# Expert batches of the last layer sorted on the chip and run as fourteen equal-expert pairs with split weights

## The chip, the cores and the metric

The kernel runs on one core of a Trainium2 chip. The metric is the device time of one execution in microseconds (us); the kernel before takes 820.3 us (median of 3 runs, 820.11 to 820.77). TensorE (PE) does the matmuls, ScalarE (ACT) the activation functions and copies, VectorE (DVE) the elementwise work, GpSimd (POOL) a few copies, and SyncE (SP) issues the transfers (DMAs).

## The reference

32 batches of 128 rows x 128 features go through four layers, each added to the residual `x`.

```python
# layer 0: 8 experts and a shared one, every batch through all of them, weighted by gates (F = 512)
x = x + (1-sg) * sum_e fside[b,e] * ((silu(x@Wg[e]) * (x@Wu[e])) @ Wd[e]) + sg * ((silu(x@Sg) * (x@Su)) @ Sd)
# layer 1: gelu, 96 shared columns, 32 columns by the batch's expert (16 experts)
h = gelu(x @ fc1_w.T + fc1_b);  x = x + concat([h @ fc2_w.T + fc2_b, h @ experts_w[itok15[b]].T + experts_b[itok15[b]]])
# layer 2: one 128x128 matrix a batch, chosen by category (64 categories)
x = x + x @ W[itok63[b]] + b[itok63[b]]
# layer 3: a shared gated FFN and one expert's gated FFN a batch, expert itok_B_0_2[b] in 0..2
share  = (gelu(x @ sWi0) * (x @ sWi1)) @ sWo
expert = (gelu(x @ Wi0[e_b]) * (x @ Wi1[e_b])) @ Wo[e_b]
w = softmax(relu(concat([expert[:,0], share[:,0]]) @ g0) @ g1)      # one pair of weights a batch, from its row 0
x = x + expert * w[0] + share * w[1]
```

All of it is float32. In layer 3 a batch needs nothing of another batch, so the batches may be run in any order.

## The kernel before

**Layout.** The residual is held transposed in `xT` (128 features x 32 batches x 128 rows). A group is 4 batches, 512 columns; there are 8 groups, in 4 pairs of groups. A matmul takes a 128x128 weight tile and streams columns.

**Two kinds of matmul.** The large ones go by `three`: weights and values are each split into a high part (rounded to fp32r by a copy on ACT) and a low part (the rest, a subtraction on DVE), and three fp32r matmuls are added up: high x high, low x high, high x low. In the profile these are the lines L907, L908 and L909. The small ones, on 128 columns of one batch, use plain float32: the layer-3 experts (`expert_in`, L1039, and `expert_down`, L1064), `l1_down` (L981), `l2` (L990) and the gate (L1071, L1072, L1080). The profile records a plain float32 matmul of 128 columns as two MATMULs.

**Stages.** Layer 0 runs 9 rounds of 32 tiles (0 to about 593 us), one tile being 9 fp32r matmuls of 512 columns. Layers 1 and 2 run group by group (`l1_slot`, to about 648 us): fc1, then `l1_down` of the group before, then `l2` of the group before that. Layer 3 runs 8 slots, one a group. A slot of the first seven groups has 8 steps k:

- k even: `expert_in(g, j)` for batch j = k/2 (gate matrix into `psG0`, up matrix into `psU0`), then `expert_down` of the batch before into `psY1`;
- k odd: `shared_in` of chunk c (`psG1`, `psU1`, 512 columns), then `shared_down` of the chunk before into `psY0`.

For each k, ACT runs the gelu (`gelu`, L452) and DVE the product into `hid` (L779). Only the shared chunks are split: ACT `shared_hi` (L428), DVE `shared_lo` (L513). ACT takes the results out (`shared_out`, `expert_out`); DVE computes the gate weights of a pair of groups (`gate_columns` to `gate_weights`) during the next pair, and mixes expert, share and residual in 16 operations on 128 columns (`mix_shared`, L723, and `mix_expert`, L734). The last group has 12 steps, with its shared part in halves of 256 columns.

**Order.** Each engine's program is written out by hand; engines wait on semaphores that count finished operations. A waiting instruction holds all behind it on its engine. Expert weights (768 KB a batch) are loaded by SP from the expert's place in device memory, whose number SP reads from `idxs`; four buffers `eb(j)` hold them, and batch j of the next group is loaded when `e_done` says that the buffer is free. SP also loads the `wcat` matrices of layer 2 (`load_cat`, 4 x 64 KB a group, two groups ahead) and stores a group's output as one DMA.

Of the kernel before, what the change touches and what calls it, by code (L numbers as in the profile page):

```python
# [18 lines left out]
F32 = mybir.dt.float32  # L19
# [5 lines left out]
P = 128  # L25
B = 32
# [23 lines left out]
RBUF = RING_AT + 2 * FC * 2 * GT  # L50
LAST = NG - 1
LAST_RING = LAST % 4 - 1
HALF = P // 2
# [11 lines left out]
def build_kernel(nc, xt, fside, sgate, idx, wsets, fc1_t, fc1_b, fc2_t, ex_t, tab1, W2, b2,  # L65
                 w3, g0, g1, out):
    with ExitStack() as ctx:
# [27 lines left out]
        fc1T = sb("fc1T", [P, F])  # L95
        fc1b = sb("fc1b", [P, 4 * FC])
        exT = sb("exT", [P, E1, FC, PART])
# [9 lines left out]
        xs_hi = sb("xs_hi", [P, 2, GT], F32R)  # L107
        xs_lo = sb("xs_lo", [P, 2, GT], F32R)
        idxb = sb("idxb", [E2, 2, B], I32)
        idxf = sb("idxf", [E2, 2, B])  # L110
        row_id = sb("row_id", [E2, 1], I32)
        row_f = sb("row_f", [E2, 1])
        table1 = sb("table1", [E1, P])
# [15 lines left out]
        h1f = h1[:, :, :, :].rearrange("p a c n -> p (a c n)")  # L129
        esb = h1f[:, 2 * F:6 * F].rearrange("p (a j n) -> p a j n", a=2 * 2, j=GB)  # L130
# [12 lines left out]
        def shid(c, lo):  # L143

            return (xlo if lo else xhi)[:, c * GT:(c + 1) * GT]

# [35 lines left out]
        xshi, xslo = sem("xshi"), sem("xslo")  # L182
        g3, u3, gelu3, mul3 = sem("g3"), sem("u3"), sem("gelu3"), sem("mul3")
# [7 lines left out]
        TL0 = ROUNDS * TILES  # L191

# [4 lines left out]
        def _(sp):  # L197
# [19 lines left out]
            sp.dma_start(fc1T[:, :], fc1_t).then_inc(l1w_in, 16)  # L217
            sp.dma_start(w2[:, 0, 0, :, 0:SHARED], fc2_t).then_inc(l1w_in, 16)
            sp.dma_start(exT[:, :, :, :], ex_t).then_inc(l1w_in, 16)
            sp.dma_start(idxb[:, :, :], idx[0:2, :].partition_broadcast(E2)).then_inc(g_in, 16)  # L220
            sp.dma_start(table1[:, :], tab1).then_inc(g_in, 16)
            sp.dma_start(table2[:, :], b2).then_inc(g_in, 16)
            with nc.allow_non_contiguous_dma(reason="128 x 4 and 128 x 2 numbers"):
                sp.dma_start(fc1b[:, 0:FC], fc1_b).then_inc(g_in, 16)
                sp.dma_start(g1s[:, :], g1).then_inc(g_in, 16)
            sp.dma_start(g0s[:, :, :], g0).then_inc(g_in, 16)
# [5 lines left out]
            load_set(0, NE, 3 * (ROUNDS - 2))  # L232
            load_set(1, NE + 1, 3 * (ROUNDS - 1))

            def load_cat(b, half, j):
                n = sp.value_load(idxs[0:1, 1, b], min_val=0, max_val=E2 - 1)
# [3 lines left out]
            def load_expert(b, j, free):  # L240
                n = sp.value_load(idxs[0:1, 2, b], min_val=0, max_val=E3 - 1)
                if free is not None:
                    sp.wait_ge(e_done, free)
                sp.dma_start(eb(j), w3[bass.ds(n, 1)].rearrange("a p f -> (a p) f")).then_inc(eb_in[j], 16)

            sp.wait_ge(idx_in, 16)
            for half in range(2):
                for j in range(GB):
                    load_cat(bass.ds(half * GB + j, 1), half, j)

            for j in range(GB):
                if j == 0:
                    sp.wait_ge(wlo_done, 3 * (ROUNDS + 1))
                load_expert(bass.ds(j, 1), j, None)

            def load_cats(p, half):

                sp.wait_ge(l2_ready, 2 * p + half - 1)
                for j in range(GB):
                    load_cat(bass.ds(8 * p + (half * GB + j), 1), half, j)  # L260

            with sp.Fori(1, NPAIR) as p:
                for half in range(2):
                    load_cats(p, half)

            def load_experts(p, count):
                for i in range(count):
                    load_expert(bass.ds(8 * p + (GB + i), 1), i % GB, 8 * p + (i + 1))

            def finish_pair(p):  # L270
                for half in range(2):
                    sp.wait_ge(o_done, 2 * GB * p + GB * (half + 1))
# [963 lines left out]
```

## Time and profile before

| | |
|---|---|
| median of the runs | 820.3 us |
| profiled execution, its own time | 818.94 us |
| span of the profiled execution | 817.0 us |
| PE busy | 808.8 us (99%) |
| PEld (weight loads) busy | 689.8 us (84%) |
| DVE busy | 583.8 us (71%) |
| ACT busy | 440.5 us (54%) |
| POOL busy | 17.8 us (2%) |
| granted PE clock | 1.00 to 800 us, 0.98 from there to the end |

The profiled execution lies 1.94 us above its span and 1.4 us under the median. A row of the timeline gives start, duration, engine, line, what is written and read, a count where rows were merged, and in brackets the idle time before it and what ended it. PE records overlap: the time that a matmul takes of a stream is the distance between two starts, not the duration of one.

### The profile page before, as it was taken

To read this page: it belongs to the slowest core of one execution; us is meant where nothing else is said; L and a number is where in the kernel's file an instruction comes from. 1 tells how busy PE (TensorE), PEld (TensorE's weight loads), DVE (VectorE), ACT (ScalarE), POOL (GpSimd) and SP (SyncE) were. 2 spreads that over 40 slices of the span, in tenths; PEclk is the share of its full clock that TensorE was granted. 3 is DMA by queue.
4 is the path that set the end of the run, shared out by engine and by line. 5 is a ranking of instruction groups with operands and counts; after the bars stand their busy time and mean duration, and the time that the engine had idled before them with its cause. 6 is when DMAs were issued, how large, how long until landed. Compare 5 with 4: busy or idle time off the path is not lost. (4 is left out here: it accounts for less than half of the span.)

```text
span 817.0 us, 14140 instructions
## 1 busy us (share of the span) xinstructions
PE 808.8 (99%) x4158; PEld 689.8 (84%) x4158; DVE 583.8 (71%) x1216; ACT 440.5 (54%) x793; POOL 17.8 (2%) x47
## 2 busy tenths in 40 slices
PE   8999999999999999999999999999999999999997
PEld 7888888888888888888888888888889999999996
DVE  7987777777877787778777777778743354555666
ACT  6655555555655555555555555555564434444443
POOL 0300000000000000000000000001011000000000
PEclk9999999999999999999999999999999999999999
DMA  8001001001001001000100200000301134444541
GB/s 305 5 1 40 0 1 40 1 0 41 0 0 39 1 0 39 2 1 0 39 0 0 67 0 0 0 1 1 136 19 39 39 116 169 168 167 180 180 157 52
DMA packets 15329, 41.82 MB, mean 51 GB/s; under 512 B 2642, under 2 KB 7586, under 8 KB 15138
## 3 DMA queue, kind: packets, MB, share of 16 engines
q1 hardware_dynamic: 15122, 40.91, 14.2%
q14 instruction: 47, 0.39, 0.1%
q8 instruction: 16, 0.26, 0.1%
q10 hardware_dynamic: 144, 0.26, 0.1%
HBM read 39.07 MB, written 2.10 MB: 50 GB/s over the span
## 5 line engine op out<-in xcount | busy, mean ns | idle before, releaser
L343 ACT ACTIVATE act<-psG 128x512 f32<-128x512 f32 x288 | 172.2, 598 | 243.7 <-PE psG L909 243.7
L560 DVE TENSOR_TENSOR hid<-act,psU 128x512 f32<-128x512 f32 x288 | 197.8, 687 | 121.9 <-ACT act L343 115.6
L513 DVE TENSOR_TENSOR rbuf<-hid,rbuf 128x512 fp32r<-128x512 f32 x288 | 197.0, 684 | 0.0
L349 ACT ACTIVATE rbuf<-hid 128x512 fp32r<-128x512 f32 x288 | 179.5, 623 | 2.0 <-DVE hid L560 1.6
L907 PE MATMUL psY<-rbuf 128*128 128x512 f32 x288 | 112.1, 389 | 0.0
L909 PE MATMUL psY<-rbuf 128*128 128x512 f32 x288 | 112.0, 389 | 0.0
L908 PE MATMUL psY<-rbuf 128*128 128x512 f32 x288 | 112.0, 389 | 0.0
L907 PE MATMUL psG<-xhi,rbuf 128*128 128x512 f32 x287 | 111.9, 390 | 0.1
L908 PE MATMUL psG<-xhi,rbuf 128*128 128x512 f32 x287 | 111.7, 389 | 0.0
L907 PE MATMUL psU<-xhi,rbuf 128*128 128x512 f32 x287 | 111.7, 389 | 0.0
L909 PE MATMUL psG<-xlo,rbuf 128*128 128x512 f32 x287 | 111.7, 389 | 0.0
L908 PE MATMUL psU<-xhi,rbuf 128*128 128x512 f32 x287 | 111.7, 389 | 0.0
L909 PE MATMUL psU<-xlo,rbuf 128*128 128x512 f32 x287 | 111.7, 389 | 0.0
L541 DVE SCALAR_TENSOR_TENSOR xT<-psY,gates,xT 128x128 f32<-128x128 f32 x288 | 98.8, 345 | 2.3 <-PE psY L909 2.3
L452 ACT ACTIVATE act<-psG 128x512 f32<-128x512 f32 (+1 forms) x68 | 38.9, 572 | 94.4 <-PE psG L1039 52.1
L779 DVE TENSOR_TENSOR hid<-act,psU 128x512 f32<-128x512 f32 x56 | 38.5, 688 | 63.8 <-ACT act L452 34.7
L907 PEld LDWEIGHTS psY<-rbuf 128*128 128x128 f32 x288 | 54.1, 188 | 11.5 <-issue 0.4
L907 PEld LDWEIGHTS psG<-xhi,rbuf 128*128 128x128 f32 x287 | 53.9, 188 | 11.7 <-DVE rbuf L513 0.5
L909 PEld LDWEIGHTS psY<-rbuf 128*128 128x128 f32 x288 | 54.1, 188 | 11.2
L908 PEld LDWEIGHTS psY<-rbuf 128*128 128x128 f32 x288 | 54.1, 188 | 11.2
L908 PEld LDWEIGHTS psU<-xhi,rbuf 128*128 128x128 f32 x287 | 53.9, 188 | 11.2
L909 PEld LDWEIGHTS psG<-xlo,rbuf 128*128 128x128 f32 x287 | 53.9, 188 | 11.2
(139 smaller groups left out, 920.2 us busy)
## 6 DMA issues: line engine op xcount, KB each, us to landing
raw<-in_w SPq DMA_DIRECT2D x16, 768.0 KB, 4.3
ebuf<-in_w SPq DMA_DIRECT2D x16, 768.0 KB, 4.3
raw<-in_wsets SPq DMA_DIRECT2D x9, 768.0 KB, 4.3
wcat<-in_W SPq DMA_DIRECT2D x32, 64.0 KB, 1.7
xT<-in_xt SPq DMA_DIRECT2D x7, 256.0 KB, 5.6
out_x<-h SPq DMA_DIRECT2D x7, 256.0 KB, 5.4
exT<-in_ex_t SPq DMA_DIRECT2D x1, 1024.0 KB, 10.5
raw<-in_wsets SPq DMA_DIRECT2D x2, 256.0 KB, 3.8
```

Source lines behind the costliest of these rows:

```text
L343: sc.activation(act[:, c % 2, :], psG[c % 2][:, :], ACT.Silu).then_inc(silu_done, 1)
L349: sc.activation(ring((s - 1) // FC % 2, k, 0), hid[:, k, :], ACT.Copy).then_inc(hi_done, 1)
L452: sc.activation(act[:, k, 0:width], psG[k][:, 0:width], ACT.Gelu_apprx_tanh).then_inc(gelu3, 1)
L513: ve.tensor_tensor(dst, value, hi.bitcast(F32), ALU.subtract).then_inc(done, 1)
L541: ve.scalar_tensor_tensor(out=xb, in0=psY[s // FC % 2][:, c * P:(c + 1) * P], scalar=gates[:, bass.ds(T - 8, 1)], in1=xb, op0=ALU.mult, op ...
L560: ve.tensor_tensor(hid[:, c, :], act[:, c % 2, :], psU[c % 2][:, :], ALU.mult).then_inc(mul_done, 1)
L779: ve.tensor_tensor(hid[:, k % 4, :], act[:, k % 2, :], psU[k % 2][:, :], ALU.mult).then_inc(mul3, 1)
L907: pe.matmul(bank_, whi, mhi, start=start, stop=False)
L908: pe.matmul(bank_, wlo, mhi, start=False, stop=False)
L909: return pe.matmul(bank_, whi, mlo, start=False, stop=stop)
```

## The change

- **Sorting.** DVE computes from the 32 expert numbers a place for each batch (`pair_keys`, `positions`, `find_order`): each even and the next odd occurrence of one expert form a pair, pairs are ordered by their later batch, single ones come last. With three experts there are at least 14 pairs. Between these steps the keys go to device memory and come back spread over rows (5 small DMAs and one for the result `perm`, all of SP). It runs during `l1_slot`.
- **Gathering.** POOL copies the batches in sorted order into `xg` (`gather`), 4 copies a group; layer 3 reads `xg` instead of `xT`. Outputs are stored one batch at a time at the place that `perm` gives; the last two odd ones by ACT's queue.
- **Split weights.** During rounds 1 to 8 of layer 0 ACT and DVE split the expert matrices into high and low parts (`part_high`, `part_low`: 16 thirds of 128x512), and SP loads them in (4 x 1 MB) and stores the split in device memory (`w3_split`, 4 x 2 MB). ACT waits for the last store before it goes on to layer 1.
- **Pairs.** In the first seven groups `expert_in` and `expert_down` run on 256 columns by `three`, two of the four weight tiles a step; the values are split by `expert_hi` (ACT) and `expert_lo` (DVE). Four slots hold the split weights of a pair (1.5 MB each, `load_pair`), the shared splits move into `xhi` and `xlo`. The last group keeps the plain float32 path (`single_in`, `single_down`).
- **Order on ACT and DVE.** The high part of step k-1 now comes ahead of the gelu of step k, and the low part ahead of the product.
- **Mixing.** For the first two pairs of groups POOL multiplies by the gate weights (`scale`, 16 operations on 128 columns a pair), and DVE adds on 512 columns (`add_shared`, `add_expert`); after that as before.

```diff
@@ SP @@
-            with sp.Fori(1, NPAIR) as p:
-                load_set(0, 2 * p, 6 * p - 3)
-                load_set(1, 2 * p + 1, 6 * p)
+            def store_parts(n):
+                sp.wait_ge(part_lo, PART_THIRDS * (n + 1))
+                sp.dma_start(w3_split[:, 2 * PART_THIRDS * n * F:2 * PART_THIRDS * (n + 1) * F], h1f[:, :]) \
+                    .then_inc(part_out, 16)
+                sp.wait_ge(part_out, 16 * (n + 1))
...
+            for n in range(NPAIR - 1):
+                load_set(0, 2 * n + 4, 6 * n + 9)
+                load_set(1, 2 * n + 5, 6 * n + 12)
+                store_parts(n)
+                load_parts(n + 1)
...
+            def load_pair(q):
+                g, pr = q // 2, q % 2
+                n = sp.value_load(perm[0:1, 1, 2 * q:2 * q + 1], min_val=0, max_val=E3 - 1)
+                if g >= 2:
+                    sp.wait_ge(e_done, 4 * (g - 2) + 2 * (pr + 1))
...
+            to_rows(0, key_row, rank_of[:, 0:1], 1)
+            to_rows(1, pos_row, rank_of[:, 1:2], 2)
+            load_cats(2)
+            order_out()
+            load_pair(0)
+            load_cats(3)
+            load_pair(1)
+            load_cats(4)
+            load_pair(2)
+            load_cats(5)
+            load_pair(3)
+            load_cats(6)
+            load_cats(7)
...
@@ GpSimd @@
+            def gather(g):
+                pool.wait_ge(x3_done, min(4 * (g + 2), B))
...
+            pool.wait_ge(perm_in, 16)
+            pool.wait_ge(w2_ready, B)
+            for g in range(LAST):
+                gather(g)
+            scale(0)
+            gather(LAST)
+            scale(1)
@@ ScalarE @@
+                    if r > 0 and t in (13, 21):
+                        part_high(p, 2 * r - 2 + t // 16)
+            sc.wait_ge(part_out, 16 * NPAIR)
...
                 for k in range(8):
+                    if k % 2 == 1:
+                        expert_hi(g, k // 2)
+                    elif not first or k >= 2:
+                        shared_hi(*((g, k // 2 - 1) if k else (g - 1, FC - 1)))
                     gelu(8 * g + k)
-                    if k % 2 == 0 and (not first or k >= 2):
-                        shared_hi(*((g, k // 2 - 1) if k else (g - 1, FC - 1)))
@@ TensorE @@
-            def expert_in(g, j):
-                pe.wait_ge(eb_in[j], 16 * g + 16)
+            def expert_in(g, half, i):
+                slot_, cols = 2 * half + i // 2, slice(i // 2 * 2 * P, (i // 2 + 1) * 2 * P)
+                if i % 2 == 0:
+                    pe.wait_ge(pair_in[slot_], 8 * g + (16 - 8 * half))
+                for bank_, q, free, done in ((psG, 0, gelu3, g3), (psU, 1, mul3, u3)):
+                    reach(pe, free, 8 * g + (2 * i - 1))
+                    for n in range(2):
+                        c = 2 * (i % 2) + n
+                        mm = three(bank_[0][:, n * 2 * P:(n + 1) * 2 * P], pair_w(slot_, q, 0, c), pair_w(slot_, q, 1, c),
+                                   xs(half, 0)[:, cols], xs(half, 1)[:, cols], True, True)
+                    mm.then_inc(done, 1)
```

**TensorE, one even step of a layer-3 slot.** Before, one batch: `psG0` and `psU0` are written by 4 matmuls each and `psY1` by 4 for the batch before, all of 128 columns in plain float32 (`ebuf` is the expert's weights).

```order
L1039 MATMUL psG<-xT,ebuf 128x128 [waits gelu3,eb_in3]
L1039 MATMUL psG<-xT,ebuf 128x128 x3
L1039 MATMUL psU<-xT,ebuf 128x128 [waits mul3]
L1039 MATMUL psU<-xT,ebuf 128x128 x3
L1064 MATMUL psY<-hid,ebuf 128x128 [waits mul3]
L1064 MATMUL psY<-hid,ebuf 128x128 x3
L907 MATMUL psG<-xs_hi,rbuf 128x512 [waits gelu3]
```

The same step in the changed kernel, half of a pair (L1165 to L1167 are the three lines of `three`; the `psU` rows, left out, read as those of `psG`, with a wait for `mul3`):

```order
L1165 MATMUL psG<-xhi,rbuf 128x256 [waits gelu3]
L1166 MATMUL psG<-xhi,rbuf 128x256
L1167 MATMUL psG<-xlo,rbuf 128x256
L1165 MATMUL psG<-xhi,rbuf 128x256
L1166 MATMUL psG<-xhi,rbuf 128x256
L1167 MATMUL psG<-xlo,rbuf 128x256
...
L1165 MATMUL psY<-xhi,rbuf 128x256 [waits elo]
L1166 MATMUL psY<-xhi,rbuf 128x256
L1167 MATMUL psY<-xlo,rbuf 128x256
L1165 MATMUL psY<-xhi,rbuf 128x256
L1166 MATMUL psY<-xhi,rbuf 128x256
L1167 MATMUL psY<-xlo,rbuf 128x256
```

Twelve float32 matmuls of 128 columns have become eighteen fp32r matmuls of 256, and the down matmuls wait for the low part (`elo`) instead of the product (`mul3`). The shared step is the same in both.

**DVE, two steps of a layer-3 slot.** Before, one low part (L513) for every two products (L779), behind the product:

```order
L779 TENSOR_TENSOR hid<-act,psU 128x512 [waits e_done,u3,gelu3]
L765 REGISTER_ALU
L513 TENSOR_TENSOR xlo<-hid,xhi 128x512 [waits shi]
L771 REGISTER_ALU
L779 TENSOR_TENSOR hid<-act,psU 128x512 [waits slo,u3,gelu3]
L723 ISA
```

Changed, a low part (L677) ahead of every product (L1040), with the additions of the mix between them:

```order
L677 TENSOR_TENSOR xlo<-hid,xhi 128x512 [waits shi]
L1032 REGISTER_ALU
L1040 TENSOR_TENSOR hid<-act,psU 128x512 [waits elo,u3,gelu3]
L973 ISA
L975 ISA [waits o_done,scaled]
L975 TENSOR_TENSOR w<-w,xg 128x512
L1022 REGISTER_ALU
L677 TENSOR_TENSOR xlo<-hid,xhi 128x512 [waits ehi]
L1032 REGISTER_ALU
L1040 TENSOR_TENSOR hid<-act,psU 128x512 [waits slo,u3,gelu3]
```

Each product now stands behind the low part of the step before it, and that one waits for ACT's high part (`shi`, `ehi`).

## Rows read from the trace of the kernel before

**Rows 1.** The page, busy time of each engine

```profile
PE 808.8 (99%) x4158; PEld 689.8 (84%) x4158; DVE 583.8 (71%) x1216; ACT 440.5 (54%) x793; POOL 17.8 (2%) x47
```

**Rows 2.** Busy time by stretch: PE, PEld, DVE, ACT, POOL, clock, DMA, GB/s

```profile
700.00:720.00 20.00, 20.00 (x143) 18.41 (x142) 11.80 (x30) 8.47 (x17) 0.00 (x0) 1.00 0.47 164
```

**Rows 3.** Chain that ended last, layer 3: start, us, what

```profile
670.27 0.89 PE psG L1039 x8
...
698.91 0.89 PE psG L1039 x8
```

**Rows 4.** Timeline of PE, layer 0, the same matmul in two tiles

```profile
560.56 0.39 PE L907 MATMUL psY<-rbuf 128*128 128x512 f32 x1
...
562.60 0.39 PE L907 MATMUL psY<-rbuf 128*128 128x512 f32 x1
```

**Rows 5.** Timeline of PE, layer 3, one shared step

```profile
707.32 0.39 PE L908 MATMUL psG<-xs_hi,rbuf 128*128 128x512 f32 x1
...
708.95 0.39 PE L909 MATMUL psY<-xlo,rbuf 128*128 128x512 f32 x1
```

**Rows 6.** Timeline, last group: fp32r matmuls of 256 columns in a row

```profile
799.28 0.28 PE L907 MATMUL psU<-xs_hi,rbuf 128*128 128x256 f32 x1
799.28 0.19 PEld L908 LDWEIGHTS psU<-xs_hi,rbuf 128*128 128x128 f32 x1
...
799.85 0.28 PE L909 MATMUL psY<-xlo,rbuf 128*128 128x256 f32 x1
...
809.20 0.29 PE L907 MATMUL psG<-xs_hi,rbuf 128*128 128x256 f32 x1
...
810.13 0.28 PE L909 MATMUL psY<-xlo,rbuf 128*128 128x256 f32 x1
```

**Rows 7.** Timeline, last group: product, high part, low part, next product

```profile
806.81 0.42 DVE L844 TENSOR_TENSOR hid<-act,psU 128x256 f32<-128x256 f32 x1 [0.60 <-ACT act L452]
...
807.26 0.42 ACT L474 ACTIVATE xhi<-hid 128x256 fp32r<-128x256 f32 x1 [0.49 <-DVE hid L844]
...
807.71 0.42 DVE L513 TENSOR_TENSOR xlo<-hid,xhi 128x256 fp32r<-128x256 f32 x1 [0.41 <-ACT xhi L474]
...
808.05 0.41 DVE L844 TENSOR_TENSOR hid<-act,psU 128x256 f32<-128x256 f32 x1
```

**Rows 8.** Timeline of DVE and ACT, layer 3, with the gate's chain

```profile
706.45 0.69 DVE L779 TENSOR_TENSOR hid<-act,psU 128x512 f32<-128x512 f32 x1 [1.63 <-ACT act L452]
707.05 0.68 DVE L513 TENSOR_TENSOR xlo<-hid,xhi 128x512 fp32r<-128x512 f32 x1
...
709.70 0.17 DVE L693 TENSOR_SCALAR gden<-gtanh 128x16 f32<-128x16 f32 x1
...
710.63 0.18 DVE L708 TENSOR_TENSOR gw<-gexp,grec 128x16 f32<-128x16 f32 x1
710.85 0.62 ACT L428 ACTIVATE xhi<-hid 128x512 fp32r<-128x512 f32 x1
```

**Rows 9.** Timeline, layer 0, DVE with and without POOL at work

```profile
24.03 0.79 DVE L513 TENSOR_TENSOR rbuf<-hid,rbuf 128x512 fp32r<-128x512 f32 x1
24.23 3.37 POOL L306 COPY w<-exT 128x128 f32 x8
...
26.07 0.68 DVE L513 TENSOR_TENSOR rbuf<-hid,rbuf 128x512 fp32r<-128x512 f32 x1
```

**Rows 10.** Busy time by stretch (as rows 2), four expert loads in flight

```profile
588.00:589.00 1.00, 1.00 (x6) 0.84 (x5) 0.89 (x3) 0.36 (x1) 0.00 (x0) 1.00 1.01 418
```

**Rows 11.** Page, DMA issues: count, KB each, us from issue to landing

```profile
wcat<-in_W SPq DMA_DIRECT2D x32, 64.0 KB, 1.7
```

**Rows 12.** Timeline, layers 1 and 2: `add_l2` of two groups, and SP's loads

```profile
611.14 1.12 DVE L631 SCALAR_TENSOR_TENSOR xT<-psX,bias,xT 128x128 f32<-128x128 f32 x4
...
611.82 2.67 SPq L237 DMA_DIRECT2D wcat<-in_W  x3
...
618.37 1.12 DVE L631 SCALAR_TENSOR_TENSOR xT<-psX,bias,xT 128x128 f32<-128x128 f32 x4
```

More of the change, by code:

```diff
@@ L248, in _, with load_cats, hop_out, to_rows @@
                 for j in range(GB):
-                    load_cat(bass.ds(half * GB + j, 1), half, j)
-            for j in range(GB):
+                    load_cat(half * GB + j, half, j)
+            store_parts(NPAIR - 1)
+            def load_cats(g):
+                sp.wait_ge(l2_ready, g - 1)
+                for j in range(GB):
+                    load_cat(g * GB + j, g % 2, j)
+            def hop_out(dst, src):
+                sp.dma_start(dst, src).then_inc(hop, 16)
+            def to_rows(row, sorted_by, col, wanted):
+                sp.wait_ge(sort_ok, wanted)
+                with nc.allow_non_contiguous_dma(reason="32 numbers"):
+                    sp.dma_start(perm_f[row:row + 1, :].rearrange("o b -> b o"), col).then_inc(hop, 16)
+                sp.wait_ge(hop, 16 * (2 * row + 1))
+                sp.dma_start(sorted_by[:, :], perm_f[row:row + 1, :].rearrange("o b -> (o b)").partition_broadcast(B)) \
+                    .then_inc(hop, 16)
@@ L252, in _, with load_single @@
+            def load_single(j):
+                n = sp.value_load(perm[0:1, 1, 2 * PAIRS + j:2 * PAIRS + j + 1], min_val=0, max_val=E3 - 1)
                 if j == 0:
                     sp.wait_ge(wlo_done, 3 * (ROUNDS + 1))
-                load_expert(bass.ds(j, 1), j, None)
-            def load_cats(p, half):
-                sp.wait_ge(l2_ready, 2 * p + half - 1)
-                for j in range(GB):
[L260 to L272, printed above, removed]
-                    sp.dma_start(out[:, bass.ds(8 * p + half * GB, GB), :], osb[:, half, :, :]) \
-                        .then_inc(out_sem[half], 16)
-            load_experts(0, 2 * GB)
@@ new lines, in _ @@
+            load_cats(2)
[9 more added lines that the diff above has]
+            load_cats(7)
+            for j in range(GB):
+                load_single(j)
+            for g in range(2, LAST):
+                load_pair(2 * g)
+                if g in (4, 6):
+                    store_group(g - 4, g - 3)
+                load_pair(2 * g + 1)
+                if g in (4, 6):
+                    store_group(g - 3, g - 2)
@@ L770, in l3_slot @@
                     K = 8 * g + k
+                    if k % 2 == 1:
+                        expert_lo(g, k // 2)
+                    elif not first or k >= 2:
+                        shared_lo(*((g, k // 2 - 1) if k else (g - 1, FC - 1)))
                     ve.wait_ge(gelu3, K + 1)
@@ L779, in l3_slot @@
                     ve.tensor_tensor(hid[:, k % 4, :], act[:, k % 2, :], psU[k % 2][:, :], ALU.mult).then_inc(mul3, 1)
-                    if k % 2 == 0 and (not first or k >= 2):
-                        shared_lo(*((g, k // 2 - 1) if k else (g - 1, FC - 1)))
                     if first:
```

328 lines of the change are left out of this document (256 added, 72 removed).

## The prediction

> **What bounds the kernel now.** I read the page first: PE is busy 99% of the span, DVE 71%, ACT 54% [rows 1]. The stretches say the same of layer 3, which the change is about: of 20 us PE is busy 20.00, DVE 11.80, ACT 8.47, at a granted clock of 1.00 [rows 2]. So the time there is the sum of PE's matmuls, and what another engine or a load does counts only where PE has to wait for it. The chain of waits shows the beat: from one `psG` group of an expert to the same one six batches on it is 698.91 - 670.27 = 28.64 us, 4.77 us for one batch's expert step and one shared step [rows 3]. Of it the expert step has three groups (gate, up, down) of 0.89 us, 2.68 us, and the shared step 9 matmuls of 512 columns at (708.95 - 707.32)/7 = 0.233 us, 2.10 us [rows 5]. The sum, 4.78, is the beat.
>
> **Pairs on PE.** A pair of batches needs 3 x 4 weight tiles times three matmuls, 36 of 256 columns, where two batches took 48 records of plain float32, 2 x 2.68 = 5.36 us. The last group before already streams fp32r matmuls of 256 columns: 799.85 - 799.28 over 5 is 0.114 us apart, 810.13 - 809.20 over 8 is 0.116 [rows 6]. I take 0.115: 36 x 0.115 = 4.14 us a pair, 2.07 an even step, and the beat becomes 2.07 + 2.10 = 4.17 us, 0.61 less. Seven groups with four beats each: 28 x 0.61 = 17.1 us. Ends: at 0.116 it is 16.6; at 0.114, and with the shared matmuls at the 0.227 us of layer 0 ((562.60 - 560.56)/9, [rows 4]), where no plain float32 stands between them, the beat is 2.05 + 2.04 = 4.09 and the gain 19. The spacing in layer 3 is longer than in layer 0 for a reason that the trace does not show, so I keep 0.233 in the sum.
>
> **What takes the cover.** A step of PE is now 4.17/2 = 2.08 us, and DVE has a ring in it: product k, its high part on ACT, its low part on DVE, product k+1. The last group shows this ring on 256 columns: 806.81 product, 807.26 high, 807.71 low, 808.05 next product, so each hand-over between engines is 0.03 us behind an operation of 0.42, and the next DVE operation follows 0.34 after the start of one [rows 7]. On 512 columns the operations take 0.69 and 0.62, and DVE starts the next 0.60 after one [rows 8]: (0.69 + 0.03) + (0.62 + 0.03) + 0.60 = 1.97 us. That is under 2.08, by 0.11 us a step. What else DVE does in a step (an addition of the mix, the low part of the next values, 0.60 each) falls while ACT makes the high part: from 0.60 to 1.37 us behind the product's start DVE has nothing of the ring to do. Only the gate chain is longer, 710.63 + 0.18 - 709.70 = 1.11 us [rows 8]; it pushes the ring by 0.34 once in 16 steps, which win back 1.8. PE asks for a low part late: with `psU` of step k-1 ready at T, the low part is there at about T + 2.15 (0.10 + 0.72 + 0.65 + 0.68), and the down matmuls that read it stand behind a down, an in, a down and an in group, T + 4.2. So 2 us of lag are covered. ACT has a high part (0.62), a gelu (0.60) and at most one copy (0.6) in a step, 1.8 of 2.08. I cost all this at nothing; without the cover it is the first rival.
>
> **POOL.** It gathers 32 batches and scales 32 tiles of 128 columns. Eight copies of that width took 3.37 us beside a busy DVE, 0.42 each, and a DVE subtraction beside POOL took 0.79 against 0.68 us alone [rows 9]. One pair's 16 products are 6.7 us, some three steps, in which about six DVE operations take 0.11 longer: 0.7 us in 16 steps, with the 0.34 of the gate still under the 1.8. The first four products (1.7 us) are wanted three steps (6.2 us) after the gate weights begin. Below nothing it can't be; from above, all of it on the path for two pairs would be 2 us. The Trainium skill ("GPSIMD Engine Reference", section Specifications) states that POOL's SBUF interface is shared with VectorE and contends with instructions of two SBUF inputs, and the trace agrees (0.79 against 0.68 us). The low parts, which the change doubles, are of that kind, so this rule speaks against it; by the page alone no size follows, by the row the 0.7 us do.
>
> **Layer 0.** 16 high and 16 low parts of 0.6 to 0.7 us go to ACT and DVE in the middle of rounds of 32 tiles, two a round. A tile is 2.04 us [rows 4], DVE's own work in it 0.69 + 0.68 + 0.35 = 1.72, so a push of 0.69 is gone after two to three tiles. Zero. The loads and stores (4 x 1 and 4 x 2 MB) share nothing with PE: with DMA at 418 GB/s PE kept its six matmuls a us [rows 10]. New is ACT's wait for the last store. It is issued after tile 22, nine tiles (18 us) ahead of the end, and 2.1 MB at 418 GB/s are 5 us. Zero, unless a store runs at under 130 GB/s.
>
> **Layers 1 and 2.** The sort's 17 small DVE operations (about 0.2 us each) stand ahead of a low part needed more than a slot later. The six small transfers take about 1.7 us each by the nearest row [rows 11]; the order is then known near 624 us, and POOL can gather once its last column copy is done, near 640, before layer 3 starts near 648. SP's queue decides more: it now has `load_pair` ahead of each `load_cats`. A group takes 618.37 - 611.14 = 7.23 us [rows 12]; in it a pair (1.57 MB) and four matrices (0.26 MB) need 4.4 us at 418 GB/s. The tightest is group 3: pair 0 issued near 624 lands near 630, the matrices behind it near 631, wanted at 631.7. I cost it at 0 and keep 1 us for the upper end. From layer 3 on, a slot is loaded two groups (33 us) ahead.
>
> **End.** The last group is the same. SP must read the place of a batch after its wait and before the DMA: in the same kernel SP's first load starts 611.82 - 611.14 = 0.68 us after DVE, released by the same matmul, started [rows 12]. A plain wait would have cost about 0.1, so I add 0.6 us; 0 to 0.7 are the ends.
>
> **Sum.** -17.1 + 0.6 = -16.5 us. The profiled execution would go from 818.94 to 802.4 (span 817.0 to 800.5); it lies 1.4 us under the median, so the median goes from 820.3 to 803.8 us. Its own range: 801.2 (gain 19) to 806 (0.116, 1 us for the matrices, 1 us for POOL).
>
> **Rivals.**
> 1. *DVE's ring sets the beat.* For it: only 0.11 us of 2.08 is free, and register operations stand between the waits. Against: the hand-overs of 0.03 in rows 7. Were nothing beside the ring hidden, two groups would need 16 x 1.97 + 6 x 0.60 + 1.9 (the gate's operations) = 37.0 us on DVE against 33.4 + 0.8 (gate matmuls) = 34.2 on PE: 2.8 more, 3.5 times, 10 us. Time 813.8; with a third of it 807.
> 2. *Layer-2 matrices late.* At half the rate a group's loads need 8.8 us, 1.6 more than the 7.23; four times 1.6 makes 6.4 us: 810.2. Rows 10 speak against it.
> 3. *Weight loads bind (slower).* One load takes 0.19 us [rows 6]. If a 256-column matmul has to wait for its own load, a pair takes 36 x 0.19 = 6.84 us against 5.36 before: 14 x 1.48 = 20.7 us more than before, 841.6 with the end's 0.6. It decides from a spacing of 5.36/36 = 0.149 us on. Against it: in rows 6 the next load starts with the matmul and the spacing is 0.114. For it: those are runs of at most a dozen, with gaps between.
> 4. *The store holds layer 1.* At 60 GB/s it takes 35 us, 17 more than the cover, and eats the gain: 820.8.
>
> **Chances.** Forecast 0.78, rival 1 0.11, rival 2 (and small stalls together) 0.05, rival 3 0.04, rival 4 0.02. The likeliest is 803.8. With 800.8 to 810 at most 0.15 is left out: most of rival 1's upper half, rivals 3 and 4, and 0.03 below. A change under 0.2% (1.6 us) can't be told from none: faster 0.94, same 0.02, slower 0.04.
>
> **What would show it.** In layer 3 of the changed kernel: a beat of 4.17 us between `psG` groups of 256 columns; PE busy 20.0 in stretches of 20 us, and no idle time of PE on `elo` or `slo`; low part to product on DVE 0.60 apart, and product to product near 2.08 with some idle time released by PE (rival 1: none, and PE idle on `elo`). DVE's busy share there rises to 80% and more. Spacing of the 256-column matmuls 0.115 (rival 3: 0.15 or more), of the shared ones 0.233 or 0.227. PE idle on `wcat` between 624 and 660 us is rival 2, ACT idle at 593 us on a DMA is rival 4. The forecast is wrong in its main term if the beat is above 4.3 or below 4.0 us.

## The result, and the profile after

The changed kernel takes 811.3 us (median of 4 runs, 810.57 to 812.5) against 820.2 us (818.92 to 820.77) of the kernel before beside it: a ratio of 0.990, 95% interval 0.9887 to 0.991. That is 8.9 us faster, and 7.5 us slower than the 803.8 predicted; it lies 5.3 us above the forecast's own range (801.2 to 806) and 1.3 us above the wider one stated with the chances (800.8 to 810). The profiled execution took 811.76 us with a span of 809.8, so 7.2 us of span went where 16.5 were forecast.

The page of the changed kernel, busy time of each engine (answers to [rows 1]):

```profile
PE 796.4 (98%) x3990; PEld 677.9 (84%) x3990; DVE 611.0 (75%) x1260; ACT 465.7 (58%) x837; POOL 54.6 (7%) x112
```

Its busy time by stretch, columns as in [rows 2]: PE, PEld, DVE, ACT, POOL, granted clock, DMA share, GB/s.

```profile
632.00:635.00 3.00, 0.00 (x0) 0.00 (x0) 0.86 (x4) 0.00 (x0) 0.15 (x1) 1.00 0.94 368
636.00:637.00 1.00, 0.74 (x3) 0.75 (x4) 0.00 (x0) 0.00 (x0) 0.00 (x0) 0.50 0.64 246
700.00:720.00 20.00, 20.00 (x133) 18.35 (x133) 15.48 (x33) 12.40 (x24) 8.54 (x11) 1.00 0.23 82
```

The last row is nearly the forecast's picture: PE full in layer 3, with ACT at 62% and DVE at 77% (80% and more was forecast). The first is not: PE does nothing in these three microseconds of layer 2, and behind that the granted clock is at its lower level of 1.2 GHz. The timeline of PE in the changed kernel shows what it waits for (start, duration, line; in brackets the idle time before it):

```profile
636.26 2.07 PE L1248 MATMUL psX<-xT,wcat 128*128 x8 [4.57 <-DMA wcat<-in_W]
...
646.45 1.06 PE L1248 MATMUL psX<-xT,wcat 128*128 x8
...
654.49 0.36 PE L1165 MATMUL psG<-xhi,rbuf 128*128 128x256 f32 x1
...
726.95 0.28 PE L1165 MATMUL psG<-xhi,rbuf 128*128 128x256 f32 x1
...
729.10 0.40 PE L1165 MATMUL psG<-xhi,rbuf 128*128 128x512 f32 x1
...
731.17 0.28 PE L1165 MATMUL psG<-xhi,rbuf 128*128 128x256 f32 x1
...
779.37 1.05 PE L1310 MATMUL psG<-xg,raw 128*128 128x128 f32 x8
```

The same places in the kernel before, timeline of PE:

```profile
631.56 1.06 PE L990 MATMUL psX<-xT,wcat 128*128 x8
...
646.89 1.06 PE L1039 MATMUL psG<-xT,raw 128*128 128x128 f32 x8
...
787.35 1.05 PE L1039 MATMUL psG<-xT,raw 128*128 128x128 f32 x8
```

These starts divide the difference of the spans:

| stretch | before | after | difference |
|---|---|---|---|
| start to the first expert group of layer 3 | 646.89 | 654.49 | +7.6 |
| the first seven groups of layer 3 | 140.46 | 124.88 | -15.6 |
| last group and end | 29.65 | 30.43 | +0.8 |
| span | 817.0 | 809.8 | -7.2 |

The first line breaks up further. The layer-2 group that stood at 631.56 comes at 636.26, 4.7 us late, and what follows it is 2.9 us later still: behind it the matmuls of 512 columns run 0.43 us apart until 642.5 (the chain of waits has them at 638.33, 638.76, 639.18 and so on), instead of 0.23. That is the lower clock. Layers 0 and 1 stand where they stood, to 0.03 us, up to the group at 624.31.

Why the matrices are late is in SP's timeline (start of the issues, the time that they take, line):

```profile
602.01 0.32 SPq L329 DMA_DIRECT2D perm_f<-rank_of  x1
...
615.70 3.69 SPq L307 DMA_DIRECT2D wcat<-in_W  x4
619.80 0.34 SPq L338 DMA_DIRECT2D perm_i<-found_i  x1
625.46 0.28 SPq L340 DMA_DIRECT2D perm<-perm_i  x1
628.80 0.38 SPq L352 DMA_DIRECT2D rbuf<-w_split  x1
629.96 3.67 SPq L307 DMA_DIRECT2D wcat<-in_W  x4
```

and in the DMA view of the same kernel (count, KB each, us from issue to landing; answers to [rows 11]):

```profile
wcat<-in_W SPq DMA_DIRECT2D x32, 64.0 KB, 2.7
perm_f<-rank_of SPq DMA_DIRECT2D x2, 0.1 KB, 3.2
key_row<-perm_f SPq DMA_DIRECT2D x1, 4.0 KB, 3.9
pos_row<-perm_f SPq DMA_DIRECT2D x1, 4.0 KB, 4.1
perm_i<-found_i SPq DMA_DIRECT2D x1, 0.2 KB, 5.6
```

The six transfers of the sort were costed at 1.7 us each, the time of a 64 KB matrix. The first five took 3.3, 3.9, 3.0, 4.1 and 5.6 us (the view gives 3.2 for the middle of the first and the third), so none was as fast as the matrix, though all are far smaller. The sixth was issued at 625.46, and the first pair 3.3 us behind it. So the order was known at about 628 us and not at 624.

Not every transfer counts, as DVE's timeline shows:

```profile
611.11 0.22 DVE L877 TENSOR_SCALAR same<-key_row,rank_of 32x32 f32<-32x32 f32 x1
...
618.80 0.23 DVE L884 TENSOR_SCALAR at_pos<-pos_row,row_f 32x32 f32<-32x32 f32 x1 [0.38 <-DMA pos_row<-perm_f]
```

The row of keys had landed at 609.2 (605.31 + 3.9), and DVE came to it at 611.11, behind other work of its program; for the second row it waited 0.38 us. So the first four transfers delayed the chain by 0.4 us only. The fifth, `perm_i`, took 3.9 us more than its price, and nothing covered it; the sixth and the read behind it account for the rest of the 4.8 us.

SP waits for the order ahead of everything else, `load_cats(3)` among it. The four issues of `load_cats(3)` start 1.1 us apart ((3.67 - 0.34)/3, one issue taking 0.34; [rows 12] had nearly that already, 2.67 us for three), the last at 633.29, and it lands 2.73 us later, at 636.02. PE's group wanted the matrices at 631.7. From the issue of the first pair to the start of this group it is 636.26 - 628.80 = 7.46 us, so a pair issued at 624 would have given 631.5: the slack was 0.2 us, and 4.8 late less 0.2 is the wait of 4.57.

### The profile page after: what moved, and what is told of

Its sections match the earlier page's. It is cut to its first block, busy times and chain, and to the rows that moved or that the text cites. A ratio compares the mean times of both kernels' runs of the same rounds, so it can differ in the third digit from the quotient of the medians.

```text
span 809.8 us, 14109 instructions
## 1 busy us (share of the span) xinstructions
PE 796.4 (98%) x3990; PEld 677.9 (84%) x3990; DVE 611.0 (75%) x1260; ACT 465.7 (58%) x837; POOL 54.6 (7%) x112
## 4 chain that ended last, share of the span: by engine, by line
PE 94%; DMA 3%; DVE 1%; SPq 1%; issue 0%; ACT 0%; DVEq 0%
PE psG L1165 10%; PE psG L1166 10%; PE psG L1167 10%; PE psU L1165 10%; PE psU L1166 10%; PE psU L1167 10%; PE psY L1165 10%; PE psY L1166 10%; PE psY L1167 10%; PE psY L1239 2%; PE psX L1248 1%; DMA perm_i<-found_i 1%; DMA pos_row<-perm_f 1%; DMA raw<-in_wsets 0%; PE psG L1310 0%
## 5 line engine op out<-in xcount | busy, mean ns | idle before, releaser
L724 DVE TENSOR_TENSOR hid<-act,psU 128x512 f32<-128x512 f32 x288 | 197.8, 687 | 113.9 <-ACT act L486 112.6
L677 DVE TENSOR_TENSOR rbuf<-hid,rbuf 128x512 fp32r<-128x512 f32 x288 | 197.4, 685 | 0.0
L1165 PE MATMUL psG<-xhi,rbuf 128*128 128x512 f32 (+1 forms) x379 | 142.1, 375 | 0.2 <-DVE rbuf L677 0.2
L1166 PE MATMUL psG<-xhi,rbuf 128*128 128x512 f32 (+1 forms) x379 | 140.9, 372 | 0.0
L1165 PE MATMUL psU<-xhi,rbuf 128*128 128x512 f32 (+1 forms) x379 | 140.8, 372 | 0.0
L1166 PE MATMUL psU<-xhi,rbuf 128*128 128x512 f32 (+1 forms) x379 | 140.8, 371 | 0.0
L1167 PE MATMUL psG<-xlo,rbuf 128*128 128x512 f32 (+1 forms) x379 | 140.7, 371 | 0.0
L1167 PE MATMUL psU<-xlo,rbuf 128*128 128x512 f32 (+1 forms) x379 | 140.7, 371 | 0.0
L1165 PE MATMUL psY<-rbuf 128*128 128x512 f32 x288 | 112.1, 389 | 0.0
L1167 PE MATMUL psY<-rbuf 128*128 128x512 f32 x288 | 112.0, 389 | 0.0
L1165 PEld LDWEIGHTS psG<-xhi,rbuf 128*128 128x128 f32 x379 | 71.4, 188 | 12.7 <-DVE rbuf L677 0.7
L1165 PEld LDWEIGHTS psU<-xhi,rbuf 128*128 128x128 f32 x379 | 71.4, 188 | 12.5
L1167 PEld LDWEIGHTS psU<-xlo,rbuf 128*128 128x128 f32 x379 | 71.4, 188 | 12.4
L1166 PEld LDWEIGHTS psU<-xhi,rbuf 128*128 128x128 f32 x379 | 71.4, 188 | 12.4
L1167 PEld LDWEIGHTS psG<-xlo,rbuf 128*128 128x128 f32 x379 | 71.3, 188 | 12.3
L1166 PEld LDWEIGHTS psG<-xhi,rbuf 128*128 128x128 f32 x379 | 71.4, 188 | 12.0
L1165 PEld LDWEIGHTS psY<-rbuf 128*128 128x128 f32 x288 | 54.1, 188 | 11.5 <-issue 0.2
L1167 PEld LDWEIGHTS psY<-rbuf 128*128 128x128 f32 x288 | 54.1, 188 | 11.2
```

The lines of the kernel that those rows point to most:

```text
L677: ve.tensor_tensor(dst, value, hi.bitcast(F32), ALU.subtract).then_inc(done, 1)
L724: ve.tensor_tensor(hid[:, c, :], act[:, c % 2, :], psU[c % 2][:, :], ALU.mult).then_inc(mul_done, 1)
L1165: pe.matmul(bank_, whi, mhi, start=start, stop=False)
L1166: pe.matmul(bank_, wlo, mhi, start=False, stop=False)
L1167: return pe.matmul(bank_, whi, mlo, start=False, stop=stop)
```

## Experiments

The theory is that the gap of 7.6 us is one wait with a consequence: SP held group 3's matrices behind the sort's transfers, and the idle PE lost its clock. The rivals: the loads together are too many bytes for the stretch, so the wait moves on when its place is changed; and, for the other 1.5 us missing, the DVE ring in layer 3 rather than PE's own spacing. In all comparisons the kernel before ran on the same chip (median 819.06 to 819.71).

### Matrices issued inside the sort's chain

```diff
                     sp.dma_start(perm_i.rearrange("a b -> b a"), found_i[:, :]).then_inc(hop, 16)
+                load_cats(3)
                 sp.wait_ge(hop, 16 * 5)
                 sp.dma_start(perm[0:1, :, :], ...).then_inc(perm_in, 16)
+                load_cats(4)
                 sp.wait_ge(perm_in, 16)
...
             load_pair(0)
-            load_cats(3)
             load_pair(1)
-            load_cats(4)
-            load_pair(2)
             load_cats(5)
-            load_pair(3)
+            load_pair(2)
             load_cats(6)
+            load_pair(3)
```

> The changed kernel, with the layer-2 matrices of groups 3 and 4 issued while the sort's last two small transfers are on their way, and pairs 0 and 1 together behind them; the later ones are issued before the pair load that stood ahead of them. Theory (the loss outside layer 3 is PE waiting for group 3's matrices, which stand on SP's queue behind the late order and behind pair 0, 4.57 us, and the slow clock behind that wait, 3.1 us): no wait at 631 us, l2 of group 4 starts near 638.8 instead of 646.45, time 811.3 - 7.7 = 603.6 + 200 = 803.6 us. Rival (the first pairs and the matrices together are too many bytes for layer 1's time, or the wait only moves to pair 0): PE waits 3 us or more at a later matrix or at the first pair, time 808 or more.

It took 804.8 us (5 runs, 804.08 to 805.51), ratio 0.982 (0.9806 to 0.9833): 6.4 us under the changed kernel (7.7 between the spans of the two profiles), 14.5 under the one before. Timelines of SP and PE, and the stretch at the end of layer 2 and the beginning of layer 3:

```profile
620.90 3.63 SPq L307 DMA_DIRECT2D wcat<-in_W  x4
627.03 0.28 SPq L341 DMA_DIRECT2D perm<-perm_i  x1
628.27 3.65 SPq L307 DMA_DIRECT2D wcat<-in_W  x4
```

```profile
646.84 0.36 PE L1165 MATMUL psG<-xhi,rbuf 128*128 128x256 f32 x1
...
771.72 1.05 PE L1310 MATMUL psG<-xg,raw 128*128 128x128 f32 x8
```

```profile
630.00:650.00 20.00, 20.00 (x152) 18.87 (x151) 8.01 (x27) 8.19 (x12) 6.44 (x22) 1.00 0.86 326
```

Layer 3 begins at 646.84, against 646.89 in the kernel before; the whole 7.6 us are gone, and the seven groups take the same 124.88 us (771.72 - 646.84). The same bytes go through in that stretch at 326 GB/s with no wait. So it was the place in SP's queue and not the rate.

### Group 3's matrices ahead of the first pair, both still behind the order

```diff
             order_out()
-            load_pair(0)
             load_cats(3)
+            load_pair(0)
             load_pair(1)
```

> Only load_pair(0) and load_cats(3) change places on SP. This splits the wait of 4.57 us into what the queue's order costs and what the lateness of the sorted order costs. Theory: group 3's matrices are issued from 628.8 to 632.2 and the last lands near 634, so PE waits 2.5 us instead of 4.57 and the clock does not fall: 811.3 - 2.1 - 3.1 = 806.1; if it falls all the same, 809.2. Rival (order on the queue alone is at fault): the wait goes altogether, 803.6. Rival (bytes): the wait moves on to group 4's matrices, 810 or more.

811.0 us (4 runs, 810.19 to 811.83), ratio 0.9898 (0.9883 to 0.9913): nothing gained over the changed kernel in the median, though layer 3 begins 1.7 us earlier in this profile (652.82). Timeline of PE:

```profile
634.68 1.15 PE L1248 MATMUL psX<-xT,wcat 128*128 x8 [2.93 <-DMA wcat<-in_W]
...
644.68 1.15 PE L1248 MATMUL psX<-xT,wcat 128*128 x8 [2.37 <-DMA wcat<-in_W]
```

The first wait falls from 4.57 to 2.93 us, and a second one comes, since group 4's matrices now stand behind two pairs. The stretch of the first:

```profile
632.00:636.00 4.00, 1.32 (x9) 1.24 (x10) 1.04 (x5) 0.00 (x0) 0.21 (x1) 1.00 0.46 116
```

The waits sum to 5.3 us, with the clock at 1.00, against 4.57 us and the lower clock behind them. The theory had the first wait and the clock right and missed the second wait; the rival that names the bytes had the place and the time of it (810 or more). It is right as far as the two pairs go that now stand in one stretch: group 4's matrices land 5.3 to 7.8 us after their issue. But in the experiment above the same bytes cost no wait, because `load_cats(3)` and `load_cats(4)` went ahead of the pairs. What holds everything is the moment at which SP gets the order.

### One transfer of the sort written in 32 pieces instead of 64

```diff
-        perm_i = nc.dram_tensor("perm_i", (2, B), I32, kind="Internal").ap()
+        perm_i = nc.dram_tensor("perm_i", (B, 2), I32, kind="Internal").ap()
...
-                    sp.dma_start(perm_i.rearrange("a b -> b a"), found_i[:, :]).then_inc(hop, 16)
+                    sp.dma_start(perm_i, found_i[:, :]).then_inc(hop, 16)
```

(`perm` and its readers are turned in the same way.)

> The changed kernel, with the found order written to device memory as 32 pieces of 8 bytes instead of 64 of 4 bytes in transposed order. Theory (the small transfers' time goes with the number of pieces: 3.2 us for 32, 5.6 for 64): this transfer takes 3.2 us, everything behind it on SP is 2.4 us earlier, PE waits 2.2 us; 811.3 - 2.4 = 808.9, and 805.8 if the clock then stays up. Rival (a small write to device memory takes as long whatever its pieces): no change, 811.3.

808.3 us (4 runs, 807.5 to 808.74), ratio 0.9859 (0.9844 to 0.9874), 3.0 us under the changed kernel. DMA view, then PE's timeline:

```profile
perm_i<-found_i SPq DMA_DIRECT2D x1, 0.2 KB, 3.0
```

```profile
635.67 1.15 PE L1248 MATMUL psX<-xT,wcat 128*128 x8 [2.78 <-DMA wcat<-in_W]
...
643.18 1.06 PE L1248 MATMUL psX<-xT,wcat 128*128 x8
```

The same 256 bytes in 32 pieces land in 3.0 us instead of 5.6 (6.2 in two other profiles with 64 pieces, and 6.5 to 7.7 where `load_cats(3)` is issued beside them). The wait shrinks by 1.8 us, and the clock stays up: from this group's to the next one's layer-2 matmuls it is 7.51 us, against 646.45 - 636.26 = 10.19 in the changed kernel, 2.7 less. Of these 4.5 us this profile gives back 1.2, since its whole timeline runs that much later from the beginning of layer 0. So the form of one transfer of 256 bytes was worth 3.0 us of this kernel, more of it by the clock than directly.

### PE kept at work ahead of the wait

Eighteen matmuls whose results nobody reads stand ahead of the wait for group 3's matrices.

```diff
+                if isinstance(g, int) and g == 3:
+                    for _ in range(18):
+                        pe.matmul(psX[half][:, 0:P], act[:, 0, 0:P], act[:, 0, 0:P], start=True, stop=True)
                 pe.wait_ge(cat_in[half], 64 * p)
```

> The changed kernel, with PE's layer-1 loop written out and 18 dummy matmuls of 128 columns (4.0 us) ahead of the wait for group 3's matrices, where PE otherwise does nothing. The matrices come no earlier. Theory (the 1.2 GHz level granted from 635.8 to 642.5 follows from the idle time, and costs 3.1 us): the clock stays at 1.00, 811.3 - 3.1 = 808.2. Rival (the matmuls behind the wait are slow because the pair loads write SBUF at 400 GB/s): they stay at 0.43 us, 811.3.

810.1 us (4 runs, 809.57 to 811.56), ratio 0.9881 (0.9866 to 0.9896). Timeline of PE, and the stretch behind the wait:

```profile
638.86 1.16 PE L1251 MATMUL psX<-xT,wcat 128*128 128x128 f32 x8 [1.40 <-DMA wcat<-in_W]
...
646.17 1.06 PE L1251 MATMUL psX<-xT,wcat 128*128 128x128 f32 x8
```

```profile
640.00:642.00 2.00, 2.00 (x11) 1.63 (x10) 1.13 (x4) 1.25 (x2) 0.00 (x0) 1.00 0.92 382
```

With PE idle for 1.40 us instead of 4.57 the clock stays at 1.00 and the step to the next group takes 7.31 us instead of 10.19: the lower clock cost 2.9 us in the profile of the changed kernel. The medians differ by 1.2 only. Part of that is the clock itself: two of the four runs of the changed kernel had a mean granted clock of 0.997 instead of 0.994 and were 1.0 to 1.9 us shorter. So in these two the clock was low for less time, or not at all, behind the same wait; they were not profiled. Part is this profile's own matrices, which came 2.6 us later (638.86 against 636.26). Of these, 1.7 us come from the first microseconds of layer 0: there matmuls of 512 columns run 0.43 us apart until 10.5 us, and in the profile of the changed kernel 0.23 nearly from the start. The size in time therefore lies between 1.2 and 2.9 us.

### The old order on ACT and DVE

In the version with early matrices, the gelu goes ahead of the high part again and the product ahead of the low part.

```diff
                 for k in range(8):
+                    gelu(8 * g + k)
                     if k % 2 == 1:
                         expert_hi(g, k // 2)
...
-                    gelu(8 * g + k)
```

(and the same on DVE with `expert_lo`/`shared_lo` and the product)

> On top of e1_early, ACT and DVE have their order of before again: the gelu of step k ahead of the high part of step k-1, the product ahead of the low part, which opens the ring product, high, low, next product. Theory (PE's own matmuls set layer 3, the ring has cover): same time as e1_early within 1 us, 804.8, with PE's spacing unchanged at 0.12 us. Rival (the ring, 2.07 us a step in the loop by the trace, holds PE back in a way that shows as wider spacing): without it the beat falls towards 4.15 us, 802.8; or the down matmuls now wait for a low part that comes 0.7 us later, and the time rises above 806.

805.2 us (4 runs, 804.35 to 806.21), ratio 0.9825 (0.9809 to 0.9842), not to be told from the time with the new order, and the 256-column matmuls are 0.12 us apart in both. DVE's ring does not set the beat, in either order. The new order is worth little: the seven groups take 125.34 us in this profile (648.48 to 773.82) and 124.88 with it.

### Why 0.12 and not 0.115: four trials

The missing 1.5 us in layer 3 are PE's own. Each of the 36 matmuls of 256 columns of a pair was costed nearly 0.005 us too short, 2.2 us in 14 pairs, and the shared matmuls of 512 columns, at 0.230 instead of 0.233, give 0.8 back. In the last group of the kernel before, the matmuls of 256 columns come in seven longer runs, whose means lie between 0.114 and 0.119 us, four of them at 0.114 ([rows 6] are from two of the seven). In the changed kernel they are 0.12 apart, the last group's runs among them (0.119 to 0.12); there the same instructions run as before, and only the places of their operands have changed. In the kernel before I therefore moved only the tiles `xs_hi` and `xs_lo` into `xhi` and `xlo`, as the change does:

```diff
-        xs_hi = sb("xs_hi", [P, 2, GT], F32R)
-        xs_lo = sb("xs_lo", [P, 2, GT], F32R)
+        xs_hi = xhi[:, FC * GT:(FC + 2) * GT].rearrange("p (a n) -> p a n", a=2)
+        xs_lo = xlo[:, FC * GT:(FC + 2) * GT].rearrange("p (a n) -> p a n", a=2)
```

> The kernel before, with the high and low parts of layer 3's values moved from tiles of their own into groups 4 and 5 of xhi and xlo, where the changed kernel has them. In the last group the same code has its 256-column matmuls 0.1143 us apart before and 0.120 in the changed kernel. Theory A (the place of the streamed values sets the spacing): the first two runs of the last group go to 0.120, the shared matmuls of 512 columns from 0.2329 to 0.230; time within 1.5 us of before. Theory B (the place has no part in it): 0.1143 and 0.2329 stay, time as before.

Timeline of PE in its last group, the stretches of [rows 6]:

```profile
798.54 0.28 PE L908 MATMUL psU<-xhi,rbuf 128*128 128x256 f32 x1
...
799.14 0.28 PE L910 MATMUL psY<-xlo,rbuf 128*128 128x256 f32 x1
...
808.53 0.28 PE L908 MATMUL psG<-xhi,rbuf 128*128 128x256 f32 x1
...
809.49 0.28 PE L910 MATMUL psY<-xlo,rbuf 128*128 128x256 f32 x1
```

(799.14 - 798.54)/5 = 0.120 and (809.49 - 808.53)/8 = 0.120, where [rows 6] have 0.114 and 0.116. So where these tiles lie is what makes the spacing, without POOL's work, pairs or loads of split weights. The same move also gives the other half of the beat: the shared matmuls of the first seven groups are 0.230 us apart in the mean, against 0.233 before, which is the 0.230 of the changed kernel. In time both are too little to see in that kernel (819.3 us, 10 runs; ratio 0.9996, 0.9986 to 1.0006).

Which property of the place matters, three further versions did not tell. In each, one thing was moved in the version with early matrices: the expert's values and its products exchanged (second of the four), the weights read from the shared set, so that the expert path computes with other weights (third), and the odd groups' values in the tiles `fc1hi` and `fc1lo` (fourth).

```diff
-            return (xlo if lo else xhi)[:, (FC + half) * GT:(FC + half + 1) * GT]
+            return (xlo if lo else xhi)[:, (FC + 2 + half) * GT:(FC + 3 + half) * GT]
```

> On top of e1_early, the values (groups 4 and 5 of xhi and xlo) and the expert's hidden parts (groups 6 and 7) change places. Theory A (place): the spacing of the gate and up matmuls of 256 columns and that of the down matmuls change against 0.1195, in at least one of them by 0.003 us. Theory B (no part): 0.1195 for both, 804.8.

```diff
-            at = (1 + slot) * 2 * WSET + (2 * q + lo) * F + c * P
-            return rbuf[:, at:at + P]
+            return wset(1, lo, q, c)
```

> On top of e1_early, the experts' matmuls take the shared weights (set 1) instead of the pair slots, so the expert path computes with other weights; the pair loads stay. Theory C (the weights' place, or reading them while loads write beside them, makes 0.1195 of 0.115): spacing falls to 0.115, 28 x 18 x 0.0045 = 2.3 us less, 802.5. Theories A and B: unchanged, 804.8.

```diff
         def xs(half, lo):
+            if half:
+                return (fc1lo if lo else fc1hi)[:, :]
```

> On top of e1_early, the high and low parts of the values of the odd groups (1, 3, 5, 7) lie in the tiles fc1hi and fc1lo, which layer 3 has free; those of the even groups stay in xhi and xlo. One run so compares two places. Theory A (the place of the streamed values sets the spacing, as moving them did in f2): the gate and up matmuls of the odd groups and of the last group are spaced otherwise than 0.120 us, towards 0.1143, the even groups at 0.120; at most 1.5 us less than 804.8. Theory B (it was something else in the build): all at 0.120, 804.8.

All three kept 0.119 to 0.12 in the runs of layer 3. The second and the third ran once, 805.9 us each, with layer 3 beginning 1.7 us later than in the first experiment and taking the same 124.88 us; the fourth took 803.9 us (4 runs, 803.84 to 805.8), ratio 0.9816 (0.9801 to 0.9831), not to be told from the 0.982 of the first experiment. What in a tile's place costs the 0.005 us stays open.

### The place read ahead of the wait

In the version with early matrices SP reads where the batch goes before it waits for the last additions.

```diff
             for i in range(2):
+                b = sp.value_load(perm[0:1, 0, ...], min_val=0, max_val=B - 1)
                 sp.wait_ge(o_done, 4 + 3 * GB + i + 1)
-                store(LAST, 2 * i)
+                sp.dma_start(out[:, bass.ds(b, 1), :]..., osb[:, 1, 2 * i, :]).then_inc(out_sem[1], 16)
```

> On top of e1_early, SP reads the places of the last group's two batches ahead of its waits for them, not behind. Theory (the read of about 0.6 us stands between the last addition and the last DMA): SP's last DMAs start 0.1 us behind the additions instead of 0.7, 804.8 - 0.6 = 804.2. Rival (ACT's two stores end last, or the read is hidden): no change, 804.8.

Timelines of DVE and SP, the first of the last two additions and the store behind it, in this version and then in the changed kernel:

```profile
797.98 0.42 DVE L1159 TENSOR_TENSOR h<-w 128x256 f32<-128x256 f32 x1
798.57 1.42 SPq L400 DMA_DIRECT2D out_x<-h  x2
```

```profile
805.48 0.43 DVE L1157 TENSOR_TENSOR h<-w 128x256 f32<-128x256 f32 x1
...
806.65 1.42 SPq L365 DMA_DIRECT2D out_x<-h  x2
```

The store starts 0.17 us behind the addition instead of 0.74. From the addition's end to the end of the span it is 3.5 us instead of the 3.8 to 3.9 of the two versions that read late, and 3.2 before. So 0.3 us come back, too little to see in time: 805.0 us (5 runs, 803.95 to 805.33), ratio 0.9822 (0.9809 to 0.9835).

## Why the prediction was wrong

**Layers 1 and 2: the step that failed.** It was costed at 0 with 1 us kept, and it cost 7.6 us. The chain of events was named as the prediction has it (SP's queue, pair 0 ahead of group 3's matrices, 0.7 us of slack), and so was the sign to look for, PE idle on `wcat`. The price in it was wrong. The nearest row for a small transfer was one of 64 KB into on-chip memory, and I took it as the value where it was at best a lower bound: the sort's transfers are pieces of 4 bytes out to device memory (3.0 and 3.3 us for 32, 5.6 for 64) and one row read back to 32 partitions (3.9 and 4.1). Five of them are 20 us and not 8.5. Most of that is hidden under turns of DVE and SP; what failed in the sum is the fifth, 5.6 us where 1.7 stood, which nothing covers. The first pair was issued at 628.80 instead of 624, 4.8 us late, and PE waited 4.57. The slack was too small as well, 0.2 us and not 0.7, since the last of the four matrices is issued 4.5 us behind the pair and lands 2.7 us after that. With so little slack under unmeasured prices, the upper end should have carried at least the two transfers that nothing covers at a multiple of the price.

**The clock, no term of the sum.** A wait of PE was counted at its own length. Behind 4.57 us of idle PE the granted clock fell to its lower level for some six microseconds, which cost 2.9 us in the profile. After waits of 2.93, 2.78, 2.37 and 1.40 us in the profiles of the experiments it did not. The length of one wait is not all that decides, for at the end of the program, where PE's runs have gaps of up to 0.7 us between them, the clock fell 0.5 us after the last matmul in one profile and 1.5 us after it in that of the changed kernel.

**Rival 2** named the place, and its 810.2 us lie near the result by luck, for its mechanism was another: it wanted half the DMA rate for four groups. The rate was 368 GB/s in the stalled stretch, and there was one wait. That its chance was 0.05 followed from the rate alone; the queue's order had its own price in the text and no rival of its own.

**Pairs on PE: right, a little too large.** Beat 4.22 us (731.17 - 726.95), forecast 4.17: the expert half step 2.15 us instead of 2.07 (18 x 0.1195), the shared one 2.07 instead of 2.10, so 0.230 a matmul. Seven groups gave 15.6 us instead of 17.1, under the 16.6 that I had as the lower end, because both ends of the spacing came from one place of the kernel, and the experiment on the tiles shows that the change's own move makes 0.12 of the one and 0.230 of the other. With it the sum would have been 28 x (4.77 - 2.15 - 2.10) = 14.6, and with the shared matmuls as they came 15.4.

**What takes the cover: right.** The ring in the changed kernel, timeline of DVE and ACT (answers to [rows 7, 8]):

```profile
729.03 0.68 DVE L1040 TENSOR_TENSOR hid<-act,psU 128x512 f32<-128x512 f32 x1
729.82 0.63 ACT L585 ACTIVATE xhi<-hid 128x512 fp32r<-128x512 f32 x1 [0.95 <-DVE hid L1040]
...
730.49 0.69 DVE L677 TENSOR_TENSOR xlo<-hid,xhi 128x512 fp32r<-128x512 f32 x1 [0.78 <-ACT xhi L585]
731.10 0.68 DVE L1040 TENSOR_TENSOR hid<-act,psU 128x512 f32<-128x512 f32 x1
```

Low part to product is 0.61, forecast 0.60; product to product 2.07, forecast near 2.08. But the start of the high part lies 0.79 behind the product's and not 0.72, so the hand-over is 0.11 there; the ring is all but full (product, high, low, product: 0.79 + 0.67 + 0.61 = 2.07 against a half beat of 2.11). What the ring has over is less than I said. It never reached PE: between 660 and 779 us the waits list none of PE at all, and the old order, which opens the ring, makes nothing faster. Rival 1 is out.

**POOL: wrong price, no effect.** Timeline of POOL in the changed kernel:

```profile
711.46 3.17 POOL L455 TENSOR_SCALAR w<-w,gw 128x128 f32<-128x128 f32 x4 [36.34 <-DVE gw L942]
```

DVE's groups of lines beside it, between 711.5 and 724.5 us, and then between 728 and 745 us, where POOL does nothing (count, busy time, mean ns):

```profile
L677 DVE TENSOR_TENSOR xlo<-hid,xhi 128x512 fp32r<-128x512 f32 x7 | 4.8, 692 | 2.0 <-ACT xhi L579 0.9 <-ACT xhi L585 0.8
...
L677 DVE TENSOR_TENSOR xlo<-xg,xhi 128x512 fp32r<-128x512 f32 x1 | 0.8, 761 | 0.0
```

```profile
L677 DVE TENSOR_TENSOR xlo<-hid,xhi 128x512 fp32r<-128x512 f32 x8 | 5.5, 692 | 4.7 <-ACT xhi L585 2.4 <-ACT xhi L579 2.4
...
L677 DVE TENSOR_TENSOR xlo<-xg,xhi 128x512 fp32r<-128x512 f32 x1 | 0.7, 684 | 0.0
```

A multiplication of 128 columns takes 0.84 us and not the 0.42 of a copy in [rows 9], 13.2 us a pair of groups instead of 6.7. DVE waited for it 1.4 us in all, beside PE's work. The 0.11 us of contention of [rows 9] came in one of seventeen DVE operations (761 against 684 ns); the low parts of the products take 692 ns with POOL and without. The rule from "GPSIMD Engine Reference" (Specifications) in the Trainium skill, that POOL's SBUF interface is shared with VectorE and contends with its instructions of two SBUF inputs, so had a price of 0.08 us in that stretch and not 0.7.

**Layer 0: right.** Its psG groups stay 2.04 us apart, layer 2's first matmuls start at 609.87 us (609.90 before), and ACT has no wait for the last store. Rival 4 is out; so is rival 3, as the spacing is 0.12 and not 0.149.

**End: right.** +0.8 instead of +0.6, of which 0.7 behind the addition.

Sum by its own steps: -15.6 instead of -17.1, +0.8 instead of +0.6, and +7.6 that stood at 0: -7.2 us. Without the wait the other two give -14.8, which from the 819.4 us of the kernel before beside it is 804.6; the first experiment measured 804.8, and 803.8 was predicted.

## What to carry to other kernels

A new dependent chain of small DMAs is priced by its own shape (pieces, direction, device memory). Then ask which of its links other work covers: the rest belongs in the range, and where no row shows its price, at a multiple of the nearest one, above all where the queue that waits for it also carries loads that others need. Issue what is not in the chain inside its waits: that one move was worth 6.4 of the 14.5 us that the best version gains over the kernel before. A wait on the bounding engine is to be priced with the clock that it may lose, and a faster beat with the spacing that its own operands' place gives.

## What the runs showed of the hardware

- A DMA of 0.1 to 0.2 KB from on-chip to device memory took 3.0 to 3.3 us in 32 pieces of 4 bytes, 5.6 to 6.2 us in 64 pieces of 4 (6.5 to 7.7 with four matrices issued beside it), 3.0 us in 32 of 8; 128 bytes read back to 32 partitions took 3.8 to 4.4 us. A 64 KB matrix took 1.7 us in the kernel before, and 2.7 to 5.1 us when issued behind a pair of 1.5 MB. Four such issues, each with its place read by SP, start 1.1 us apart.
- In the profile of the changed kernel the granted clock fell from 1.00 to 0.50 behind 4.57 us of idle PE and came back some 6 us after PE began to work; two other executions of the same kernel had a higher mean clock (0.997 against 0.994). After idle times of 2.93 us and less in layer 2 it stayed at 1.00.
- In the same two stretches fp32r matmuls of 256 columns ran 0.114 and 0.116 us apart with two of their value tiles standing alone, and 0.120 after those tiles had moved, with the same weights and instructions; those of 512 columns went from 0.233 to 0.230. Three other places of the operands left 0.12 as it was, and which property of the place decides is not shown.
- POOL's multiplication by a column took 0.84 us for 128x128, its copy of that size 0.32 to 0.36 in the same kernel.
